# Fewer dummy matmuls, dense inputs and new orders of work in a four-layer graph kernel

## The diff under test

The dummies go from 29 (7, 12, 4, 4, 2) to 14 (10, 1, 2, 1). `sconst` moves behind `score`, and `late` from place 78 to place 5, ahead of the first `w2`, with its load from place 21 to place 6 of the queue; the first x loads go ahead of the small one. x, adj and the weights lie in HBM so that each load reads one dense block. All orders and the PSUM banks are drawn up anew, and the last pair's layer 2 runs graph by graph. No step computes anything else. The timetables of all other steps change in the same way and are cut here.

```diff
 SP_ORDER = {
-    "ldsm": [0],
-    "ldx": [(1, 2), 3, 9, 10, 11, 19, 20, 27],
-    "ldw": [4, 7, 8, 14, 22, 25, 26],
-    "ldwv": [5],
-    "ldbk": [6],
-    "lda": [12, 13, 16, 17, 18, 23, 24, 28],
-    "ldgb": [15],
-    "ldwa": [21],
+    "ldx": [(0, 1), 2, 10, 11, 15, 18, 19, 20],
+    "ldwv": [3],
+    "ldsm": [4],
+    "ldw": [5, 7, 8, 17, 21, 22, 28],
+    "ldwa": [6],
+    "ldbk": [9],
+    "lda": [12, 13, 16, 23, 24, 25, 26, 27],
+    "ldgb": [14],
...
 PE_ORDER = {
-    "sconst": [0],
-    "turn0": [(1, 2), 4, 12, 14, 27, 29, 58, 62],
-    "score": [3],
-    "w2": [5, 6, 19, 20, 36, 37, 69, 70],
-    "w10": [7, 10, 24, 25, 49, 59, 84, 85],
...
-    "agg3": [56, 64, 65, 77, 95, 109, 113, 115],
-    "wgcn": [66, 67, 72, 80, 101, 112, 116, 117],
-    "late": [78],
-    "s4row": [82, 83, 99, 108, 114, 122, 123, (127, 128)],
-    "agg4": [93, 96, 110, 118, 119, 125, 129, (131, 132)],
-    "watt": [111, 120, 121, 124, 126, 130, 133, (134, 135)],
+    "turn0": [(0, 1), 4, 15, 18, 28, 30, 54, 69],
+    "score": [2],
+    "sconst": [3],
+    "late": [5],
+    "w2": [6, 7, 20, 21, 38, 39, 64, 72],
+    "w10": [8, 11, 25, 26, 58, 59, 79, 82],
...
+    "agg3": [63, 67, 68, 77, 97, 108, 112, (113, 115)],
+    "wgcn": [70, 71, 74, 94, 102, 111, 117, (118, 119)],
+    "s4row": [88, 89, 98, 114, 116, 123, 125, (129, 130)],
+    "agg4": [95, 101, 109, 120, 121, 126, 131, (133, 134)],
+    "watt": [110, 122, 124, 127, 128, 132, 135, (136, 137)],
...
-WARM_UPS = {('sconst', 0): 7, ('turn0', 0): 12, ('turn0', 1): 4, ('score', 0): 4, ('turn0', 2): 2}
-WARM_BANK = 7
+WARM_UPS = {('turn0', 0): 10, ('turn0', 1): 1, ('turn0', 2): 2, ('sconst', 0): 1}
+WARM_BANK = 6
...
-                sp.dma_start(xs[:, p, lo:hi, :], x[:, p, lo:hi, :])\
+                sp.dma_start(xs[:, p, lo:hi, :], x[p, :, lo:hi, :])\
...
-                sp.dma_start(adj_sb[:, p, :, :], adj[:, p]).then_inc(adj_landed[p], 16)
+                sp.dma_start(adj_sb[:, p, :, :], adj[p]).then_inc(adj_landed[p], 16)
...
-                sp.dma_start(wts[:, n, :], w[:, n, :]).then_inc(w_landed[n], 16)
+                sp.dma_start(wts[:, n, :], w[n]).then_inc(w_landed[n], 16)
```

More of the change, by code:

```diff
@@ L62 @@
+    "score": [2],
+    "sconst": [3],
+    "late": [5],
[4 rows of a table added]
+    "trT": [13, 14, 27, 29, 53, 57, 81, 83],
+    "tin": [16, 17, 32, 33, 61, 62, 86, 87],
+    "tout": [19, 22, 35, 36, 65, 66, 90, 93],
+    "amT": [31, 34, 50, 51, 60, 84, 91, 92],
[4 rows of a table added]
+    "wgcn": [70, 71, 74, 94, 102, 111, 117, (118, 119)],
+    "s4row": [88, 89, 98, 114, 116, 123, 125, (129, 130)],
+    "agg4": [95, 101, 109, 120, 121, 126, 131, (133, 134)],
+    "watt": [110, 122, 124, 127, 128, 132, 135, (136, 137)],
 }
 ACT_ORDER = {
-    "h0": [(0, 1), 5, 19, 20, 39, 40, 67, 83],
@@ L66 @@
[L66 to L70, removed]
[3 rows of a table removed]
[L74 to L89, removed]
+    "h0": [(0, 1), 4, 19, 25, 38, 39, 71, 73],
+    "h0hi": [(2, 3), 7, 27, 28, 48, 50, 81, 92],
@@ new lines @@
+    "uhi": [5],
+    "whi": [6, 8, 12, 40, 41, 45, 130],
+    "bhi": [9],
+    "later": [10],
[4 rows of a table added]
+    "trans": [21, 22, 42, 43, 74, 75, 104, 108],
+    "trt": [23, 24, 44, 46, 79, 80, 109, 110],
+    "inner": [26, 30, 49, 51, 83, 86, 114, 115],
+    "amt": [47, 55, 72, 78, 90, 113, 118, 129],
+    "h2": [52, 54, 58, 66, 94, 106, 125, 133],
+    "h2hi": [53, 59, 65, 67, 98, 112, 132, 134],
+    "hwagg": [63, 64, 76, 77, 103, 127, 138, 141],
[4 rows of a table added]
+    "lth": [119, 120, 135, 152, 155, 160, 165, (172, 173)],
@@ L90 @@
+    "e4": [121, 122, 137, 154, 156, 161, 168, (174, 175)],
+    "a4hi": [126, 136, 144, 162, 163, 169, 176, (177, 178)],
+    "outl": [179],
 }
 DVE_ORDER = {
[4 rows of a table removed]
[L97 to L105, removed]
@@ L106 @@
-    "rdeg": [41, 49, 51, 77, 98, 111, 115, 193],
[12 rows of a table removed]
-    "gpre": [138, 140, 153, 167, 205, 232, 239, 243],
[10 rows of a table removed]
[5 rows of a table added]
+    "ulo": [13],
+    "wlo_d": [15, 18, 20, 70, 75, 121, 211],
+    "consts": [17],
+    "blo": [19],
+    "deg": [24, 31, 45, 46, 58, 59, 101, 102],
+    "att": [25, 29, 61, 63, 104, 105, 150, 156],
+    "rrow": [28, 33, 65, 66, 106, 107, 152, 162],
+    "degmax": [38, 43, 48, 50, 79, 113, 120, 141],
+    "rdeg": [40, 51, 62, 68, 112, 117, 153, 171],
[12 rows of a table added]
+    "gpre": [139, 144, 155, 186, 204, 237, 244, (246, 256)],
[10 rows of a table added]
@@ L130 @@
 }
 POOL_ORDER = {
[3 rows of a table removed]
-    "self": [12, 24, 29, 48, 49, 53, 71, 77],
[4 rows of a table removed]
-    "gscale": [27, 40, 41, 47, 59, 81, 86, 88],
-    "resc": [32, 39, 44, 45, 72, 73, 79, 80],
[3 rows of a table removed]
[4 rows of a table added]
+    "self": [11, 25, 31, 36, 53, 60, 71, 72],
+    "resc": [12, 27, 32, 33, 44, 82, 83, 86],
[3 rows of a table added]
+    "gscale": [46, 48, 49, 52, 68, 78, 88, (91, 92)],
[3 rows of a table added]
 }
 BANK = {
-    "score": [0],
+    "score": [2],
     "sconst": [0],
     "late": [1],
[3 rows of a table removed]
-    "trT": [2, 7, 5, 2, 4, 4, 2, 5],
-    "w10": [(4, 5), (0, 1), (6, 7), (0, 1), (6, 7), (0, 1), (0, 1), (6, 7)],
@@ L157 @@
-    "amT": [5, 5, 3, 1, 0, 4, 2, 7],
[3 rows of a table removed]
[L161 to L164, removed]
-}
-WARM_UPS = {('sconst', 0): 7, ('turn0', 0): 12, ('turn0', 1): 4, ('score', 0): 4, ('turn0', 2): 2}
-WARM_BANK = 7
[3 rows of a table added]
+    "trT": [2, 3, 0, 6, 3, 5, 1, 1],
+    "w10": [(6, 7), (4, 5), (2, 3), (4, 5), (0, 1), (6, 7), (4, 5), (6, 7)],
+    "amT": [7, 7, 4, 2, 5, 2, 3, 2],
[3 rows of a table added]
@@ L170, in in_order @@
+    "wgcn": [7, 4, 4, 3, 7, 1, 0, (1, 3)],
+    "s4row": [2, 0, 7, 2, 4, 3, 3, (1, 4)],
+    "agg4": [6, 1, 0, 2, 1, 0, 5, (4, 6)],
+    "watt": [(2, 3), (4, 5), (6, 7), (2, 3), (6, 7), (0, 1), (2, 3), (7, 6)],
+}
+WARM_UPS = {('turn0', 0): 10, ('turn0', 1): 1, ('turn0', 2): 2, ('sconst', 0): 1}
+WARM_BANK = 6
 def in_order(timetable):
@@ L182, in graph_layers @@
 def graph_layers(nc, x, adj, w, wv_t, w_att_t, small, bk, b_gcn, out):
-    pairs, feat = x.shape[1], x.shape[3]
+    pairs, feat = x.shape[0], x.shape[3]
     n_graphs = pairs * G
@@ L187, in graph_layers @@
     n_bk = bk.shape[0] // 2
-    assert x.shape[0] == P and width == 512 and len(PE_ORDER["turn0"]) == pairs
+    assert x.shape[1] == P and width == 512 and len(PE_ORDER["turn0"]) == pairs
     out_d = out.rearrange("(q b) n d -> q n b d", b=G)
@@ L1024 @@
     shared = {
-        "w": w.reshape(P, BLOCKS, -1), "wv_t": by_row(L0_gnn_Wv.T), "w_att_t": by_row(L3_gnn_w.T), "small": small,
+        "w": w.reshape(P, BLOCKS, -1).transpose(1, 0, 2), "wv_t": by_row(L0_gnn_Wv.T), "w_att_t": by_row(L3_gnn_w.T), "small": small,
         "bk": _np.concatenate([L0_gnn_bk, L0_gnn_bk]), "b_gcn": L2_gnn_bias,
@@ L1028, with by_pair @@
     shared = {f"in_{name}": _np.ascontiguousarray(a) for name, a in shared.items()}
-    def nodes_first(a, c):
+    def by_pair(a, c):
         a = a[c * own:(c + 1) * own]
-        return _np.ascontiguousarray(a.reshape(own // G, G, *a.shape[1:]).transpose(2, 0, 1, 3))
-    per_core = [{"in_x": nodes_first(x, c), "in_adj": nodes_first(adj, c), **shared} for c in range(CORES)]
+        return _np.ascontiguousarray(a.reshape(own // G, G, *a.shape[1:]).transpose(0, 2, 1, 3))
+    per_core = [{"in_x": by_pair(x, c), "in_adj": by_pair(adj, c), **shared} for c in range(CORES)]
     args = [nc.dram_tensor(name, a.shape, _mybir.dt.from_np(a.dtype), kind="ExternalInput").ap()
```

## What the kernel has to compute

```python
h = relu(layernorm(x))                                  # before every layer
# layer 0: e = leaky_relu(sj[None, :] + si[:, None] + ab);  alpha = adj * exp(e)
#          T = alpha / (alpha.sum(-1) + 1e-12)
#          x += relu(h @ Wk[0] + T @ h @ Wk[1] + T @ T @ h @ Wk[2] + bk.sum(0))
# layer 1: x += relu(concat(h, adj @ h / deg) @ W.T)
# layer 2: A = D**-0.5 @ (adj + I) @ D**-0.5;  x += relu(A @ h @ kernel + bias)
# layer 3: s = h @ w @ a;  B = exp(leaky(8 * tanh((s_i + s_j) / 8))) * adj
#          x += (B / B.sum(-1) * adj.sum(-1)) @ h @ w
```

## Baseline

| | us |
|---|---|
| time, median of 3 runs | 155.66 (155.58 to 155.75) |
| profiled execution, its own time | 155.91 |
| its span, slowest core | 154.2 |
| TensorE matmul busy | 146.8 (95%) |
| VectorE busy | 111.2 (72%) |
| ScalarE busy | 97.4 (63%) |
| GpSimd busy | 57.7 (37%) |

### Profiler output for the unedited kernel

The page is one execution under the profiler, slowest core; times in us unless marked ns, Lnnn a source line. Parts: engine busy times, 40 slices in busy tenths (PEclk is TensorE's granted clock), DMA queues, the critical chain, the costliest instruction groups (busy, mean ns, idle before and its releaser), DMA issues. The chain is left out here.

```text
span 154.2 us, 3308 instructions; the slowest of 8 cores (153.4 to 154.2 us)
## 1 busy us (share of the span) xinstructions
PE 146.8 (95%) x924; PEld 131.8 (85%) x924; DVE 111.2 (72%) x433; ACT 97.4 (63%) x232; POOL 57.7 (37%) x119
## 2 busy tenths in 40 slices
PE   7999999999999999999999999999999998987991
PEld 7999888888899888888999888888998897987891
DVE  1604864899476368655679978558799899999993
ACT  3306797579793595528764588763896499168920
POOL 3400030163421703946426310190596260625420
PEclk9999999999999999999999999999999999999999
DMA  3899996000000000000000000000000001001263
GB/s 109 180 209 258 293 220 203 4 0 0 4 0 0 4 0 4 0 0 0 2 4 0 2 0 0 4 0 0 0 2 4 0 4 68 4 0 64 74 204 136
DMA packets 6253, 7.94 MB, mean 52 GB/s; under 512 B 726, under 2 KB 4188, under 8 KB 6236
## 3 DMA queue, kind: packets, MB, share of 16 engines
q1 hardware_dynamic: 6092, 7.62, 18.1%
q10 hardware_dynamic: 144, 0.13, 0.2%
HBM read 5.65 MB, written 2.10 MB: 50 GB/s over the span
## 5 line engine op out<-in xcount | busy, mean ns | idle before, releaser
L391 POOL TENSOR_TENSOR rstd<-var_eps,minus_half 128x2 f32<-128x2 f32 (+1 forms) x34 | 23.9, 709 | 64.3 <-DVE var_eps L642 64.2
L463 ACT ACTIVATE h_of<-xs,shift,rstd 128x256 f32<-128x256 f32 x48 | 26.0, 601 | 12.3 <-DVE shift L647 11.9
L631 DVE BATCH_NORM_STATS2 stats<-xs 128x6 f32<-128x256 f32 x64 | 23.4, 412 | 3.6 <-DMA xs<-in_x 3.5
L812 PE MATMUL banks<-wts_hi,agg_hi 128*128 128x256 f32 x64 | 19.0, 297 | 0.6 <-DVE agg_lo L702 0.6
L812 PE MATMUL banks<-wts_hi,agg_lo 128*128 128x256 f32 x64 | 18.0, 281 | 0.0
L812 PE MATMUL banks<-wts_lo,agg_hi 128*128 128x256 f32 x64 | 18.0, 281 | 0.0
L678 DVE SCALAR_TENSOR_TENSOR xs<-banks,xs 128x512 f32<-128x512 f32 x16 | 11.0, 687 | 7.1 <-PE banks L950 4.4
L812 PE MATMUL banks<-wts_hi,h2t_hi 128*128 128x512 f32 x32 | 13.1, 411 | 0.0
L655 DVE TENSOR_TENSOR h0t_lo<-banks,h0t_hi 128x512 fp32r<-128x512 f32 (+1 forms) x9 | 5.6, 630 | 10.3 <-ACT h0t_hi L496 7.4
L812 PEld LDWEIGHTS banks<-wts_hi,agg_hi 128*128 128x128 f32 x64 | 12.1, 189 | 0.9 <-issue 0.8
L812 PE MATMUL banks<-wts_hi,h2t_lo 128*128 128x512 f32 x32 | 12.6, 394 | 0.0
(11 more groups left out here) (113 smaller groups left out, 388.8 us busy)
## 6 DMA issues: line engine op xcount, KB each, us to landing
xs<-in_x SPq DMA_DIRECT2D x7, 256.0 KB, 8.2
wts<-in_w SPq DMA_DIRECT2D x7, 256.0 KB, 6.0
out<-xs SPq DMA_DIRECT2D x7, 256.0 KB, 2.4
adj_sb<-in_adj SPq DMA_DIRECT2D x8, 128.0 KB, 7.7
xs<-in_x SPq DMA_DIRECT2D x2, 128.0 KB, 2.3
wv_t_sb<-in_wv_t SPq DMA_DIRECT2D x1, 256.0 KB, 5.2
w_att_t_sb<-in_w_att_t SPq DMA_DIRECT2D x1, 256.0 KB, 6.1
gcn_bias_row<-in_b_gcn SPq DMA_DIRECT2D x1, 128.0 KB, 7.6
```

Of the source, the lines that this page charges most:

```text
L391: pool.tensor_tensor(rstd[:, s, p, lo:hi], var_eps[:, s, p, lo:hi], minus_half[:, 0:hi - lo], ALU.pow)\
L463: last = act.activation(h_of[s][:, p % RING, b, :], xs[:, p, b, :], ACT.Relu, bias=shift[:, s, p, b:b + 1], scale=scale[:, p, b:b + 1])
L631: last = dve.bn_stats(stats[:, s, p, b, :], xs[:, p, b, :])
L812: last = pe.matmul(dst, left[:, c, b, :], right(c), start=(first and c == 0 and i == 0), stop=(closes and c == chunks - 1 and i == 2), ski ...
```

## Expected

It took TensorE to bound the kernel, busy without a gap from 25 to 75 us. Gains of 4.4 + 0.9 + 0.4 less 1.5 made 4.2 us, so 151.4 us, range 149.6 to 153.6.

## On the chip

Run time went up by 2.9%.

The changed kernel takes 160.1 us (median of 4 runs, 159.88 to 160.73) against 155.63 before: 1.0292 times as long, 95% interval 1.0263 to 1.0321. The slowest core of the profiled execution spans 159.0 us against 154.2.

A forecast was written before the change was run, and what follows sets the result against it.

The forecast's parts named there:

- The first turn is 5 us earlier: Head of the kernel: ten dummies starting at 1.04 us end near 5.7, so the first turn comes 5 us earlier.
- Loads would decide: Head: w_att lands near 8.5 to 9.2 us, `late` lasts to about 10, first product near 10.2: 4.4 us gained.
- 1.5 us off for the clock: First real products: with fewer dummies and gaps while loads land, part runs at the lower clock level; 1.5 us lost.
- `late` taken out of the full stretch: TensorE's full stretch: `late`, four records of 0.22 us, no longer interrupts it at 88 us; 0.9 us gained.
- The last pair graph by graph: End of the kernel: the last pair in single graphs should shorten its chain; an estimated 0.4 us gained.
- Dense inputs, nothing: Loads: the dense inputs should leave each load's time about as it is; no gain or loss counted.
- The rival: Head: low clock for some 10 us of real work, `late` and second graph pairs starved; 156.2 us; slower given 0.05.

## Looking back

### Why the prediction was wrong

It forecast 151.4 us (149.6 to 153.6), and the kernel takes 160.1.

The main cause: TensorE does the first real products late and at half its clock. The changed kernel runs out of dummies at 5.7 us, its cores wait 3.3 to 4.7 us for the first h, and then work at 1.2 GHz, on the slowest core to 20.6 us, so that this core reaches the first w10 product (the step behind the w2 products) at 22.49 us and not 17.99; the rest takes 136.5 us after and 136.2 before. With the small load put first again and the 29 dummies restored, and everything else as changed, the kernel took 155.69 us, 0.9986 of the time before (0.9964 to 1.0007). Either one alone left every execution above 157 us: small load alone 158.11 us, dummies alone 157.13 to 161.70.

Step by step:

- "The first turn is 5 us earlier", since the dummies end near 5.7: this is the step that failed first. The dummies did end at 5.7. But I took h as ready at the time of the kernel before, while the diff moved the small load from first to fifth in the queue. I read that line as bookkeeping. The first lines of GpSimd's program wait for this load ahead of any rstd, so h came at 10.3. With GpSimd's sum of the small load moved behind the first rstds, and the queue untouched, the turn started at 6.33 us. Nor was the 5.75 us, at which I took h as ready, true of more than the core I had read: in the same execution of the kernel before, the first h was ready between 5.75 and 7.89 us, as x landed later on other cores. With only the small load put first again, cores waited 0.5 to 2.6 us for h.
- Loads would decide, with `late` done near 10 and the first product at 10.2: w_att was never what TensorE waited for. It was issued at 3.58 us and took 6.4 to land, and `late` began at 16.98. The first product with weights came at 18.33.
- 1.5 us off for the clock: right mechanism, far too small. Turns, scores and constants, `late` and four dummies took 7.95 us on the slowest core. With small load and dummies both restored, the same work with ten dummies at full rate took 5.52 (8.10 to 13.62). Without dummies that is 5.9 against 3.2 us: the four cost 2.0 and the ten 2.3, by their starts. The w2 products, the first with weights, took 4.16 us and there 3.11, so the low clock costs 2.7 and 1.1, about 3.8 us on the slowest core, two and a half times my term. I also let the gain stand undisturbed in front of it, where the two are one trade: cutting dummies buys an early start and pays in clock.
- `late` taken out of the full stretch, 0.9 us gained: not there. From the first w10 product to the end TensorE is busy for 129.63 us after and 130.04 before, only 0.4 less, and it idles 0.7 us more (6.9 against 6.2). In all the stretch is 0.3 us longer (0.2 to 0.6 over the cores), and not shorter: the new timetables give back more than `late` freed, and no run shows which of them. At the head `late` takes 1.35 us of the critical chain at half rate, 0.68 at full.
- The last pair graph by graph, 0.4 gained: not visible. The longest waits in the tail are much the same, 1.40 us after and 1.51 before for a score. It was not tried alone.
- Dense inputs, nothing: open. On the slowest cores the 256 KB x loads took 9.0 us to land (median) against 8.2, the weights 8.1 against 6.0, but the order of the queue changed too, and no run isolates them. At the head TensorE of the slowest core waited for h alone, and h for the small load.
- The rival was named with its time, 156.2 us: the clock low for some 10 us of real work, and `late` and the second graph pairs starved by late loads. The first half happened, the second did not. The price was too low even without the late small load: with that put right the kernel took 158.11 us, and the late small load adds 2.0.

The page "TensorE: Matmul & The Clock Gate" of the Trainium skill, section "What's actually happening", says that "the default state is throttled, and activity releases the throttle", and that idling brings the low rate back. The traces agree as to the direction: every core starts at dummies of 0.22 us a record, and core 1 of the changed kernel fell from a granted 1.00 to 0.50 after it had stood. The same section says that the moment of the change depends on when the first matmul falls and varies from run to run. The traces show it vary from core to core: the first ten dummies of the changed kernel start at 1.04 us on every core, and took 3.99 us on core 2, whose rate doubled among them, and 4.64 on core 5, whose rate did not.

### What to carry to other kernels

Before a load or a dummy is moved, follow every wait on it in each engine's program order: a 4.5 KB load that a few tiny instructions need can hold up the whole chain when an engine's program waits for it ahead of everything else. Dummies are not idle time to be won back: they pay for the clock of the first real products, and have to last, without a hole, until real work can follow on every core, not only on the one whose trace was read. On eight cores it is the unluckiest core that counts, so read the first 20 us of every core, not only of the slowest: with the dummies of the kernel before cut to 14 and nothing else changed, cores of one execution spanned 149.6 to 155.5 us.

The new place of x is worth keeping. With x first in the queue, VectorE got the first of it at 2.9 to 3.6 us on every core of three runs; with the small load first, at 3.4 to 5.3 us on every core of four. x first, GpSimd's sum behind the first rstds and 29 dummies were not tried together.

### What was not expected of the hardware

- Ten dummies without a gap (4.64 us on core 5 of the changed kernel) did not raise the clock on that core, while the same ten took 3.99 us on core 2, with the clock raised among them. On core 5 the turns, scores and constants that followed after the wait of 4.70 us did not either: with some 10 us of unbroken work from 10.38 on, the rate doubled only at 20.6 us.
- The granted clock can read 1.00 while the engine runs at 1.2 GHz. On core 5 of the changed kernel dummies took 0.22 us a record from the start under a granted 1.00; 0.50 appeared ahead of the first products only on cores that had been at full rate before. Levels at the head have to be read from the length of records.
- How long TensorE stood does not alone tell whether it fell. With the 29 dummies restored and the small load left late, one core stood for 2.89 us and fell, while others of the same execution stood for up to 2.19 us and kept the clock. With ten dummies ahead of the turn and the small load first, core 5 fell after two waits of 1.06 and 0.94 us: its granted clock was 0.64 from 7 to 10 us and 0.50 from 10 to 13.
